# Cross-attention in front of a mixture of experts: masks taken out of PSUM, the order of a turn changed, and denominators from key tiles that GpSimd has added

## What was changed

- relu on ScalarE is gone. The scale is applied when q leaves PSUM. VectorE's apply_mask reads the scores out of PSUM and writes probs: the maximum with -nbias, then the minimum with bound, which is the largest number less nbias where a key is allowed and -nbias where it is masked. square adds nbias as its bias.
- GpSimd gains sum_keys: it adds the two key tiles of the squared probabilities, two heads at a time, into key_sums (one buffer), after the attend of the group before. attend takes the denominators from key_sums, with four matmuls with ones in place of eight, after those with the values.
- The order of a turn changes on all engines: scores(n,0) and its mask move to the end of the turn before; transposes, xn2t_unit, gate_unit and the copies shift; the last turn has a body of its own. On GpSimd the adds stand between the other work.
- key_sums lies where shared_base lies later, so the first load of shared_base waits for the last attend.

```diff
@@ -247,29 +248,52 @@
             nc.gpsimd.tensor_tensor(part_low[:], part[:], part_high[:].bitcast(F32),
                                     ALU.subtract).then_inc(part_low_ready, 1)
 
+        def sum_keys(i, c):
+            at_least(pool, av_ready, 4 * i + c)
+            for pair in range(2):
+                at_least(pool, probs_ready, 8 * i + 2 * c + pair + 1)
+                heads = slice(2 * pair, 2 * pair + 2)
+                nc.gpsimd.tensor_tensor(key_sums[:, heads, :], probs[:, c % 2, heads, 0, :], probs[:, c % 2, heads, 1, :],
+                                        ALU.add).then_inc(keys_summed, 1)
+
         def output_low(i, c):
             at_least(pool, o_high, 4 * i + c + 1)
             nc.gpsimd.tensor_tensor(o_t[:, 1, c, :], o_all[:, c % 2, :], o_t[:, 0, c, :].bitcast(F32),
                                     ALU.subtract).then_inc(o_low, 1)
 
-        def body(i, back=True, next1=True, next2=True):
-            if next1:
-                context_low(i + 1)
-            expert_low(2 * i)
+        def body(i, back=True, next2=True):
+            context_low(i + 1)
+            sum_keys(i, 0)
             if back:
                 inverse_std(1, i - 1, var2, eps2, rstd2)
-            if not next1:
-                shared.weight_low(pool, 0)
-                shared.weight_low(pool, 1)
+            sum_keys(i, 1)
             output_low(i, 0)
-            if not next1:
-                shared.weight_low(pool, 2)
-            output_low(i, 1)
+            expert_low(2 * i)
             if next2:
                 inverse_std(0, i + 2, var1, eps1, rstd1)
+            sum_keys(i, 2)
+            output_low(i, 1)
+            sum_keys(i, 3)
+            output_low(i, 2)
             expert_low(2 * i + 1)
+            output_low(i, 3)
+
+        def last_body(i):
+            shared.weight_low(pool, 0)
+            sum_keys(i, 0)
+            inverse_std(1, i - 1, var2, eps2, rstd2)
+            sum_keys(i, 1)
+            output_low(i, 0)
+            pool.wait_ge(xn2_ready, ST * i)
+            shared.weight_low(pool, 1)
+            sum_keys(i, 2)
+            output_low(i, 1)
+            sum_keys(i, 3)
+            expert_low(2 * i)
             output_low(i, 2)
+            shared.weight_low(pool, 2)
             output_low(i, 3)
+            expert_low(2 * i + 1)
 
         context_low(0)
         inverse_std(0, 0, var1, eps1, rstd1)
@@ -337,7 +361,7 @@
         def scores(i, c):
             at_least(pe, q_ready, 2 * i + c // 2 + 1)
             at_least(pe, k_ready, 2 * i + c // 2 + 1)
-            at_least(pe, positive, 8 * i + 2 * c)
+            at_least(pe, masked, 8 * i + 2 * c)
             for st in range(ST):
                 for h in range(4):
                     rows = slice(HEAD_DIM * h, HEAD_DIM * (h + 1))
@@ -351,14 +375,16 @@
             at_least(pe, probs_ready, 8 * i + 2 * c + 2)
             at_least(pe, v_ready, ST * (i + 1))
             at_least(pe, o_ready, 4 * i + c)
-            for what in range(2):
-                for st in range(ST):
-                    for j in range(4):
-                        h = 4 * c + j
-                        left = ones[:] if what else v_nat[:, st, h * HEAD_DIM:(h + 1) * HEAD_DIM]
-                        last = nc.tensor.matmul(av[32 * j:32 * j + 32, what, :], left, probs[:, c % 2, j, st, :],
-                                                start=(st == 0), stop=(st == ST - 1), tile_position=(0, 32 * j),
-                                                skip_group_check=True)
+            for st in range(ST):
+                for j in range(4):
+                    h = 4 * c + j
+                    nc.tensor.matmul(av[32 * j:32 * j + 32, 0, :], v_nat[:, st, h * HEAD_DIM:(h + 1) * HEAD_DIM],
+                                     probs[:, c % 2, j, st, :], start=(st == 0), stop=(st == ST - 1),
+                                     tile_position=(0, 32 * j), skip_group_check=True)
+            at_least(pe, keys_summed, 8 * i + 2 * c + 2)
+            for j in range(4):
+                last = nc.tensor.matmul(av[32 * j:32 * j + 32, 1, :], ones[:], key_sums[:, j, :], start=True, stop=True,
+                                        tile_position=(0, 32 * j), skip_group_check=True)
             last.then_inc(av_ready, 1)
 
         def o_unit(j, t):
@@ -411,44 +437,54 @@
                                         start=True, stop=True)
             last.then_inc(gate_summed, 1)
 
-        def body(i, back=True, more=True):
+        def body(i, back=True):
 
             j, n = i - 1, i + 1
-            scores(i, 0)
+            scores(i, 1)
             if back:
                 o_unit(j, 0)
                 o_unit(j, 1)
-            if more:
-                transposes(n, 0)
-            scores(i, 1)
-            if more:
-                transposes(n, 1)
-                k_unit(n, 0)
+            transposes(n, 0)
+            transposes(n, 1)
+            k_unit(n, 0)
             attend(i, 0)
-            if more:
-                q_unit(n, 0)
+            q_unit(n, 0)
+            if back:
+                xn2t_unit(j, 0, True)
+                xn2t_unit(j, 1, True)
             scores(i, 2)
-            if back:
-                xn2t_unit(j, 0, more)
-                xn2t_unit(j, 1, more)
             attend(i, 1)
             if back:
-                gate_unit(j, more)
+                gate_unit(j, True)
             scores(i, 3)
-            if more:
-                q_unit(n, 1)
+            q_unit(n, 1)
             if back:
                 gate_sum(j)
             attend(i, 2)
-            if more:
-                k_unit(n, 1)
-            else:
-                pe.wait_ge(positive, 8 * B)
-                shared.up(pe, 0, 0, 0)
+            k_unit(n, 1)
+            scores(n, 0)
             attend(i, 3)
-            if more:
-                v_unit(n, 0)
-                v_unit(n, 1)
+            v_unit(n, 0)
+            v_unit(n, 1)
+
+        def last_body(i):
+
+            j = i - 1
+            scores(i, 1)
+            o_unit(j, 0)
+            o_unit(j, 1)
+            attend(i, 0)
+            scores(i, 2)
+            attend(i, 1)
+            xn2t_unit(j, 0, False)
+            xn2t_unit(j, 1, False)
+            scores(i, 3)
+            gate_unit(j, False)
+            attend(i, 2)
+            gate_sum(j)
+            pe.wait_ge(masked, 8 * B)
+            shared.up(pe, 0, 0, 0)
+            attend(i, 3)
 
         pe.wait_ge(ident_ready, 1)
         k_unit(0, 0)
@@ -496,24 +533,14 @@
         def queries_out(n, u):
             at_least(act, q_done, 2 * n + u + 1)
             at_least(act, scores_ready, 4 * (n - 1) + 2 * (u + 1))
-            copy(q_t[:, 2 * u:2 * u + 2, :],
-                 psum[:, (2, 0)[u], :].rearrange("p (c s) -> p c s", c=2)).then_inc(q_ready, 1)
-
-        def relu(i, c):
-
-            at_least(act, av_ready, 4 * i + c - 1)
-            at_least(act, scores_ready, 4 * i + c + 1)
-            for pair in range(2):
-                heads = slice(2 * pair, 2 * pair + 2)
-                nc.scalar.activation(probs[:, c % 2, heads, :, :].rearrange("p h t s -> p (h t s)"),
-                                     sc[:, heads, :].rearrange("p h s -> p (h s)"), ACT.Relu,
-                                     bias=nbias[:, 0:1], scale=scale).then_inc(positive, 1)
+            nc.scalar.activation(q_t[:, 2 * u:2 * u + 2, :], psum[:, (2, 0)[u], :].rearrange("p (c s) -> p c s", c=2), ACT.Copy,
+                                 scale=scale).then_inc(q_ready, 1)
 
         def square(i, c):
             for pair in range(2):
                 at_least(act, masked, 8 * i + 2 * c + pair + 1)
                 x = probs[:, c % 2, 2 * pair:2 * pair + 2, :, :].rearrange("p h t s -> p (h t s)")
-                nc.scalar.activation(x, x, ACT.Square).then_inc(probs_ready, 1)
+                nc.scalar.activation(x, x, ACT.Square, bias=nbias[:, 0:1]).then_inc(probs_ready, 1)
 
         def v_out(n, t):
             at_least(act, v_done, ST * n + t + 1)
@@ -546,56 +573,55 @@
             at_least(act, part_stored, 32 * nth)
             copy(part_high[:], part[:]).then_inc(part_high_ready, 1)
 
-        def body(i, back=True, more=True):
+        def body(i, back=True):
             j, n = i - 1, i + 1
-            relu(i, 0)
-            if more:
-                context_high(n)
-            else:
-                act.wait_ge(k_done, 2 * B)
-                shared.weight_high(act, 0)
+            context_high(n)
             square(i, 0)
+            square(i, 1)
+            tokens_high(n, 0)
+            tokens_high(n, 1)
             expert_high(2 * i)
-            if more:
-                tokens_high(n, 0)
-            relu(i, 1)
-            if more:
-                tokens_high(n, 1)
-            else:
-                act.wait_ge(v_done, ST * B)
-                shared.weight_high(act, 1)
-            square(i, 1)
-            if more:
-                queries_out(n, 0)
             output_high(i, 0)
```

(136 more changed lines are left out.)

## The program it belongs to

```python
def sparse_norm(scores, nbias):
    t = jax.nn.relu(scores + nbias[0])
    t = t * t
    return t / (t.sum(-1, keepdims=True) + IEPS)
b, q, _ = iQ.shape
s = iK.shape[1]
rq = (iQ @ Wq.T).reshape(b, q, H, ADIM)
kv = (iK @ Wkv.T).reshape(b, s, 2, H, ADIM)
rk, rv = (kv[:, :, 0], kv[:, :, 1])
scores = jnp.einsum('bqhd,bshd->bhqs', rq, rk) / sqrt(ADIM)
scores = jnp.where(mask[:, None, :, :], jnp.float32(-1e+32), scores)
attn = sparse_norm(scores, nbias)
o = jnp.einsum('bhqs,bshd->bqhd', attn, rv).reshape(b, q, H * ADIM)
return o @ Wo.T
...
x = x + _L0_xattn_ref(_layernorm(x, axis=-1), ctx_1024, mask_BxSxS2_bk0, L0_xattn_Wq, L0_xattn_Wkv, L0_xattn_Wo, L0_xattn_nbias)
x = x + _L0_ffn_ref(_layernorm(x, axis=-1), L0_ffn_w_gate, L0_ffn_w1_e, L0_ffn_w3_e, L0_ffn_w2_e, L0_ffn_w1_s, L0_ffn_w3_s, L0_ffn_w2_s)
```

## The kernel as it stood

| what | value |
| --- | --- |
| time, median of 3 (range) | 1707.24 us (1706.79 to 1712.73) |
| profiled execution, its time / its span | 1712.07 / 1710.3 us |
| granted TensorE clock over the span | 0.987 |
| TensorE busy over the span | 1617.3 us (95%) |
| VectorE, ScalarE, GpSimd busy | 1027.9, 681.6, 786.3 us |
| first and last relu of the attention stage start at | 40.3 and 680.6 us |
| scores(i,0) of two turns in a row start at | 403.96 and 444.33 us |
| 60 to 740 us: TensorE, VectorE, ScalarE, GpSimd busy | 630.75, 497.51, 417.31, 278.28 of 680 us |
| 800 to 1710 us: the same | 891.39, 452.30, 225.83, 490.32 of 910 us |

### Profiler output for the unedited kernel

One profiled execution on the slowest core, in us unless ns is written; L12 is line 12 of the kernel. 1 busy time (PEld: TensorE's weight loads), 2 busy tenths in 40 slices (PEclk: granted clock), 3 DMA queues, 4 the chain that ended last, 5 costly groups with the idle time before them and its releaser, 6 DMA issues.

```text
span 1710.3 us, 36217 instructions
## 1 busy us (share of the span) xinstructions
PE 1617.3 (95%) x11308; PEld 1314.5 (77%) x11309; DVE 1027.9 (60%) x1635; ACT 681.6 (40%) x1050; POOL 786.3 (46%) x752
## 2 busy tenths in 40 slices
PE   5899999999999996999999999999999999999996
PEld 5677777777777773889999977888878888878775
DVE  4677777777777777487767544444444444444443
ACT  3566666666666666311111122222222222222221
POOL 1344444444444433304861125755555555555553
PEclk9999999999999997999999999999999999999999
DMA  5365565555555554234222477977888777876664
GB/s 193 138 255 199 205 205 201 203 208 199 188 185 199 190 180 150 97 111 106 99 84 77 167 285 192 207 179 183 184 183 188 182 183 179 186 180 109 112 104 58
DMA packets 100269, 288.03 MB, mean 168 GB/s; under 512 B 14128, under 2 KB 16176, under 8 KB 99440
## 3 DMA queue, kind: packets, MB, share of 16 engines
q1 hardware_dynamic: 68176, 211.08, 35.0%
q0 software_dynamic: 32032, 76.16, 24.3%
HBM read 164.52 MB, written 122.68 MB: 168 GB/s over the span
## 4 chain that ended last, share of the span: by engine, by line
PE 65%; issue 11%; DVE 10%; POOL 7%; ACT 5%; DMA 2%; POOLq 0%; ACTq 0%; DVEq 0%; SPq 0%
PE banks L63 55%; PE banks L1410 3%; DVE probs L699 3%; POOL expert_part_low L247 3%; PE banks L359 2%; DMA out_rows<-result,row_of_place 2%; DVE rec L706 2%; POOL rstd L237 2%; PE banks L1433 2%; ACT probs L516 1%; ACT probs L508 1%; PE banks L344 1%; ACT expert_part_high L547 1%; POOL o_t L252 1%; POOL var_eps L234 1%
## 5 line engine op out<-in xcount | busy, mean ns | idle before, releaser
L63 PE MATMUL banks<-expert_weights,rows_t 128*128 x1716 | 464.8, 408 | 4.2 <-issue 2.0
L63 PEld LDWEIGHTS banks<-expert_weights,rows_t 128*128 128x128 f32 x1716 | 301.6, 188 | 61.4 <-issue 11.0
L1345 POOL DMA_INDIRECT out_rows<-result,row_of_place x143 | 227.8, 1593 | 181.9 <-DVE result L1538 130.4
L699 DVE TENSOR_TENSOR probs<-probs,bound 128x1024 f32<-128x1024 f32 x128 | 174.7, 1405 | 88.4 <-ACT probs L508 88.2
L63 PE MATMUL banks<-expert_weights,hidden_t 128*128 x858 | 221.7, 393 | 1.4 <-DVE hidden_t L1530 1.4
L1330 POOL DMA_INDIRECT rows<-xn_rows,token_of_place x143 | 150.7, 1054 | 130.5 <-DVE row_of_place L1290 57.0
L63 PE MATMUL banks<-shared_tokens_split,shared_w 128*128 128x256 f32 x1536 | 190.9, 285 | 1.6 <-DVE shared_tokens_split L921 1.6
L63 PEld LDWEIGHTS banks<-shared_tokens_split,shared_w 128*128 128x128 f32 x1536 | 188.1, 193 | 5.3 <-issue 2.2
L63 PEld LDWEIGHTS banks<-expert_weights,hidden_t 128*128 128x128 f32 x858 | 157.4, 188 | 42.7 <-issue 2.7
L1538 DVE TENSOR_SCALAR result<-banks,rows 128x512 f32<-128x512 f32 x143 | 107.4, 751 | 115.9 <-PE banks L63 111.7
L1486 ACT CAST rows_t<-banks 128x512 fp32r<-128x512 f32 x143 | 84.0, 587 | 197.2 <-PE banks L1410 196.9
(11 more groups left out here) (187 smaller groups left out, 2439.3 us busy)
## 6 DMA issues: line engine op xcount, KB each, us to landing
expert_part<-in_w_experts SPq DMA_DIRECT2D x32, 768.0 KB, 6.5
weights_high<-expert_part_high SPq DMA_DIRECT2D x32, 768.0 KB, 3.3
weights_low<-expert_part_low SPq DMA_DIRECT2D x32, 768.0 KB, 4.0
expert_weights<-weights_high SPq DMA_DIRECT2D x16, 1536.0 KB, 9.8
expert_weights<-weights_low SPq DMA_DIRECT2D x16, 1536.0 KB, 14.0
ctx_in<-in_ctx_t SPq DMA_DIRECT2D x16, 512.0 KB, 4.0
x_in<-in_x SPq DMA_DIRECT2D x16, 512.0 KB, 6.1
x_res<-in_x SPq DMA_DIRECT2D x16, 512.0 KB, 7.7
```

The lines of the kernel that those rows point to most:

```text
L63: instruction = nc.tensor.matmul(out, left, right, start=(first and n == 0 and k == 0), stop=(last and n == len(pairs) - 1 and k == 2))
L699: nc.vector.tensor_tensor(x, x, allowed, ALU.min).then_inc(masked, 1)
L1345: pool.indirect_dma_start(T["out"], bass.IndirectOffsetOnAxis(ap=plan["row"][:, b:b + 1], axis=0), result[:, b % 4, :], None, bounds_check ...
```

## Timing with the edit

Run time went up by 2.1%.

The changed kernel takes 1744.94 us (median of 4, 1743.33 to 1748.61) against 1708.12 us before: a ratio of 1.0211 with a 95% interval of [1.0191, 1.0231], so it is about 2% slower. The prediction was 1669 us, so it had the direction wrong. The profiled execution took 1743.33 us, its span is 1741.6 us, and its mean granted TensorE clock is 0.968, against 0.987 before.

A forecast was written before the change was run, and what follows sets the result against it. TensorE was taken to bound sixteen attention turns of 40.4 us; 3.2 us saved less 0.8 of new waits gave 2.4 us a turn, about 38 us in all, so 1669 us, 8 in 10 between 1650 and 1692.

The forecast's parts named there:

- what is added falls on GpSimd alone: In each attention turn, eight adds of 128x512 at 1.4 us, 11 us a turn, leave GpSimd below 30 of 38 us.
- The halved matmuls: In attend on TensorE, halving the matmuls with ones removes 1.05 us per group of heads, 2.1 us a turn.
- The wait for the sums: TensorE waits about 0.8 us a turn for GpSimd's adds, at group 2 only; other matmuls hide the other three groups.
- The way to a loss that the prediction named: GpSimd's in-order queue delivers sums 1.4 us late every group, 5.6 us a turn, ending near 1745 us; slower given 0.06.
- The reorder: At a turn's end, scores(n,0) goes ahead of attend(i,3), removing TensorE's 1.10 us wait for o_all.
- The later stages: The part of the kernel after the sixteen attention turns, until about 700 us, was to stay as it is.
- The stretching: VectorE's mask op, reading PSUM, should no longer lengthen while GpSimd subtracts: two in 2.35 us, against 3.76 stretched.

## Afterwards

### Why the prediction was wrong: a load that nobody looked at came late

**The main cause.** The changed kernel is slower (1744.94 against 1708.12 us) because the new order of GpSimd's queue delays the load of the next batch's mask. GpSimd's subtraction expert_low(2i) moved behind the correction of the first output, so the store of weights_low, which waits for it, goes out 9.8 us behind the store of weights_high in place of 3.5 us. SyncE's queue keeps its order in every trace here, so all that stand behind this store come later and in a bunch: five of 512 or 768 KB, and last the mask with 64 KB, which lands in 7.9 us and not in 2.5. VectorE then waits 3.2 us for it in a turn (44.9 us in 14 turns) with make_bound, and the next mask and the last divide stand behind that. TensorE waits 1.66 us for the mask and 2.84 us for the output, and its output projection takes 8.45 us, not 5.75. With the load of the mask alone moved ahead of that store, the kernel took 1650.0 us, and a turn 37.0 us in place of 44.3. With the subtraction alone put back ahead of that correction, VectorE never waited for the mask either, and the kernel took 1693.25 us; a turn took 39.7 us, and its trace puts the rest to the subtraction running beside VectorE's second normalisation (1.52 us each in the median, up to 3.70, against 0.55 us). With the last divide put ahead of the bound and the mask, and the load left late, it took 1676.39 us. With the adds taken out and the mask left late it took 1744.39 us, so the order does it and not the work of the adds.

**The step that failed.** The prediction priced the engines' own work and the waits between them, held that what is added falls on GpSimd alone, and had 0.8 us a turn as the only new wait. The wait for the mask's load, with all that hangs on it, stood at nothing in its sum without a reason; it cost 7.3 us a turn. The prediction never followed SyncE's queue, whose order the change leaves as it was, but whose waits hang on ops that the change moves. Before the change the mask's load was issued at 426.12 and read at 437.22, 11 us later; that slack was in the trace. After it, 405.60 to 410.3, when VectorE was ready for it, is under 5 us, and the landing takes 7.9. The bound had stood ahead of the last divide before as well, without harm; the change put the first mask of the next batch between the two, and TensorE's next scores, which come just before the output projection, wait for that mask. So a load that had been off the path became part of it.

**The clock.** The sum had no term for it. TensorE waited 1.66 us, ran matmuls for 1.15 us and waited 2.84 us; over the next 3.5 us the granted clock was 0.50 (1.2 GHz), and the projection took 2.7 us longer. Of the 7.3 us that a turn gained when the load was moved, that is more than a third. The Trainium skill, "TensorE: Matmul & The Clock Gate", part 1, says that a gate in front of the array halves its clock depending on how busy it has been; the trace agrees, with 0.50 behind the waits here and 1.00 over the stretch from 400 to 445 us once the load was moved.

**The halved matmuls: right in kind, too large.** The prediction took off 2.1 us a turn for halving the matmuls with ones, four times half of a group's span of 1.05 us. Eight instructions span 0.61 us where sixteen span 1.05, and from start to start one attend gained 0.43 us: 1.72 us a turn. Of this, 0.43 us went into a longer wait for VectorE's mask at scores(i,3). With the mask's load early, the adds were worth 1.3 us a turn, and 13 us in all (1663.12 us without them, 1650.0 us with them).

**The wait for the sums: expected 0.8 us a turn, not there.** The adds took 1.29 us each (estimated 1.4). TensorE waited for them twice in the whole stage, both in the last turn: 2.0 us in the changed kernel (and its weight loads 2.9 us), 3.9 us with the mask's load early. In the loop it never did. The way to a loss that the prediction named, sums late in every group, was put near 1745 us, where the measured time lies; that is luck, as its mechanism did not happen.

**The reorder: undersized.** The prediction gave the new order 1.1 us a turn, for TensorE's wait for o_all before the last attend, and that wait did go. Without the adds and with the mask's load early, the new order and the mask out of PSUM took a turn from 40.4 to 38.3 us, 2.1 us; no run takes the two apart. The last turn gained 16 us, as TensorE no longer waits 11.3 us there for the second normalisation, which the prediction did not look at, and the stretch before the first o_unit gained 9 us. With the load moved, the whole change takes a turn from 40.4 to 37.0 us and the kernel to 1650.0 us, more than the 2.4 us a turn and 1669 us forecast. So the named gains were there, and one load hid them. The later stages, which were to stay as they are, became 4.3 us longer in the changed kernel and 8.8 us with the load moved; the cause stays open.

**The stretching: gone from one op, back on two.** The mask op out of PSUM is steady (1.27 us median, 1.29 at most, against 3.49 at most before), as forecast. But make_bound, coming late, meets GpSimd's subtraction and takes 2.56 us in the median, against 0.42 us with the load moved. And the first normalisation, that of x_in, now meets the adds: 0.96 us in the median and 1.5 at most, against 0.55 at most before and in the run without the adds. Neither was forecast.

### What to carry to other kernels

When an op moves, look up which DMA waits for it, and then everything that stands behind that DMA on the same issuing queue; ask of each load how long lies between its issue and its first reader, and whether the new order still leaves that. A small load that needs no late result belongs ahead of a store that waits for one. When TensorE waits near the start of a long run of matmuls, ask as well what the run costs at the lower clock.

### What the runs showed of the hardware

- **Some VectorE ops from SBUF to SBUF wait out GpSimd's, others do not.** make_bound (uint8 to float, 128x512) began at 413.51 and ended at 416.10, just after GpSimd's subtraction ended at 415.83: 2.59 us against 0.42 us alone. Two normalisations took 5.06 us beside the same subtraction and the add behind it, against 1.00 us. But the reciprocal (128x256, also from SBUF to SBUF) took 1.75 us in all 64 cases, at 408.13 too, where GpSimd added from 407.84 to 410.37. Ops that read PSUM kept their time (mask 1.27 us). The Trainium skill, "SBUF — State Buffer", section "SBUF: two separate sides", says that VectorE and GpSimd share a port pair under an exclusive lock, which a VectorE op takes in a 2-port mode, or with two SBUF inputs while GpSimd reads SBUF, and that the one that comes second stands still for the whole of the other's instruction. The end of make_bound, 0.27 us behind that of the subtraction, agrees with that.
- **A small load's landing time depends on what was issued just before it.** The 64 KB mask landed in 7.9 us (median) behind a bunch of five larger transfers issued within 5 us, in 5.1 us with the subtraction put back early, in 3.1 us when issued between the two stores, and in 2.5 us before the change.
- **Halving a group of overlapped short matmuls gave back less than half of its span here.** With eight instructions of 128x32 by 128x256 in place of sixteen, the span went from 1.05 us to 0.61, and the time from start to start by 0.43 us.
